# Keys copied to their rows by 0/1 matmuls instead of by DRAM, in a transformer layer's projection

### What does this kernel compute?

```python
q = (x @ Wq.T + bq).reshape(B, S, H, hd).transpose(0, 2, 1, 3)
k = (x @ Wk.T + bk).reshape(B, S, H, hd).transpose(0, 2, 1, 3)
v = (x @ Wv.T + bv).reshape(B, S, H, hd).transpose(0, 2, 1, 3)
q = _apply_rope(q, cos, sin)      # pairs (2i, 2i+1) turned by cos and sin
k = _apply_rope(k, cos, sin)
scores = softmax(einsum('bhqd,bhkd->bhqk', q, k) / sqrt(D))
out = einsum('bhqk,bhkd->bhqd', scores, v)
```

### Which lines change?

k's parts no longer go to DRAM. An item is now q and k of 128 features together, in tiles of 128 x 2 x 512. The products with sin move from GpSimd to DVE. Two items later, PE multiplies the high and the low part of k by a 0/1 matrix (`choose`), which leaves the 48 rows of each head in PSUM, and ACT copies them into `k_all`, adding 1 in the three rows that attention needs as ones (before, two transfers wrote these). The values' bias is added by an fp32r matmul over 128 rows instead of an f32 one over one row. ACT copies values by one instruction for two token tiles, not two. All loops of the projection are unrolled. `q_sb` now exists during the projection, over its weights and x tiles, and three of its four groups for chunk 0 are loaded once the last products are done. In the last unit of attention each step has one Wo matmul from step 6 on, instead of two from step 10 on. The values' tile is laid out by token tile first, then by head group.

```diff
-            def place(c, ft):
-                sp.wait_ge(parts_free[1], 16 + (c * FT + ft + 1) * 16)
-                place_k(sp, parts_dram[1], k_all, c, ft, k_in)
+            for n in range(TOTAL):         
+                c, ft = n // FT, n % FT
+                sp.wait_ge(low_done, n + 1)
+                dst = q_dram.rearrange("a f s -> f a s")[ft * P:(ft + 1) * P]
+                sp.dma_start(dst[:, :, c * CH:(c + 1) * CH], parts[n % 2][:, :, 0].bitcast(F32)).then_inc(q_stored[n % 2], 16)
...
+                if n == TOTAL - 2:
+                    sp.wait_ge(projected, 2 * TOTAL)
+                    sp.wait_ge(v_ready, 2 * NCH)
+                    for b in range(2):
+                        sp.wait_ge(q_stored[b], 16)
+                    for g in range(NG - 1):
+                        place_q(sp, q_dram, q_sb[g], 0, g, q_in[g])
...
+            def spread_k(i):                             # PE
+                pe.wait_ge(low_done, i + 1)
+                if i > 0:
+                    pe.wait_ge(spread_free, JP * i)
+                for a in range(2):
+                    for j in range(JP):                  # JP = 4, ROWS = 32
+                        rows = slice(j * ROWS, (j + 1) * ROWS)
+                        last = pe.matmul(spread[j][:], choose[rows, a], parts[i % 2][rows, a, 1],
+                                         start=(a == 0), stop=(a == 1))
+            for n in range(TOTAL + 2):                   # PE
+                if n < TOTAL:
+                    item_of(n)
+                    values(n // FT, n % FT)
+                if n >= 2:
+                    spread_k(n - 2)
...
+            for n in range(TOTAL + 2):                   # ACT
+                if n < TOTAL:
+                    bias(n)
+                    values(n // FT, n % FT)
+                if n >= 2:
+                    spread_k(n - 2)                      # 4 activations PSUM -> k_all
...
+            def rotate(n):                               # DVE, 128 x 1024 each
+                dve.wait_ge(swapped, n + 1)
+                dve.tensor_tensor(item[n % 2][:], item[n % 2][:], cos, ALU.mult).then_inc(cosine_done, 1)
+                dve.tensor_tensor(pair[:], pair[:], sin, ALU.mult).then_inc(sine_done, 1)
+                dve.wait_ge(cosine_done, n + 1)
+                dve.wait_ge(sine_done, n + 1)
+                dve.tensor_tensor(item[n % 2][:], item[n % 2][:], pair[:], ALU.add).then_inc(rotated, 1)
+            for n in range(TOTAL):                       # DVE
+                swap(n)
+                if n > 0:
+                    low(n - 1)
+                rotate(n)
+                high(n)
+            low(TOTAL - 1)
...
-            load_q(0, 0)                                 # attention, SP
-            place_k(sp, k_parts, k_all, NCH - 1, FT - 1, k_in)
-            for g in range(1, NG):
-                load_q(0, g)
+            load_q(0, NG - 1)
...
-                elif TOK_AT <= kt < TOK_AT + TT:
+                elif TOK_AT <= kt < TOK_AT + TT * FT:
                     tok_first(kt - TOK_AT)
```

More of the change, by code:

```diff
@@ L59 @@
 SLOT = SHIFT_ROW + 3
[L60 to L70, removed]
+PLACES = PAIR * len(Q_PART)
 def place_q(sp, q_parts, q_sb, c, g, done):
@@ L97, in sem @@
             return ctx.enter_context(nc.semaphore(name))
-        RING = 4
+        TOTAL = NCH * FT
+        JP = PAIRS // FT
+        ROWS = PAIR * HD
         w_sb = sb("w_qk", [P, 2, FT, D])
+        xt = [sb(f"xt{p}", [P, FT, CH]) for p in range(2)]
         wv_sb = sb("w_v", [P, FT, D])
         b_sb = sb("b_qk", [P, 2, FT])
-        bv_sb = sb("b_v", [1, D])
-        one_row = sb("one_row", [1, P])
-        xt = [sb(f"xt{p}", [P, FT, CH]) for p in range(2)]
+        bv_parts = sb("b_v_parts", [P, D], F32R)
+        two_rows = sb("two_rows", [P, P], F32R)
         table = [sb(f"table{p}", [P, 2, CH]) for p in range(2)]
[L107 to L110, removed]
+        item = [sb(f"item{b}", [P, 2, CH]) for b in range(2)]
+        pair = sb("pair", [P, 2, CH])
+        lent = k_all[:, JP:, (NCH - 1) * CH:].rearrange("p (a t) s -> p a t s", a=2)
+        parts = [lent, sb("parts", [P, 2, 2, CH], F32R)[:]]
+        choose = sb("choose", [P, 2, P], F32R)
+        ones_rows = sb("ones_rows", [P, 1])
+        ps = [psum(f"ps_{t}", [P, CH]) for t in "qk"]
         psv = [psum(f"ps_v{a}", [P, 2, D]) for a in range(2)]
-        w_in = sem("w_qk_in")
+        spread = [psum(f"ps_spread{j}", [P, CH]) for j in range(JP)]
+        w_in = [sem(f"w_{t}_in") for t in "qk"]
         b_in = sem("b_qk_in")
@@ L125, in project @@
         low_done = sem("low_done")
-        parts_free = [sem(f"parts_free{b}") for b in range(2)]
-        k_in = sem("k_in")
+        q_stored = [sem(f"q_stored{b}") for b in range(2)]
+        spread_ready = sem("spread_ready")
+        spread_free = sem("spread_free")
         v_ready = sem("v_ready")
         v_free = sem("v_free")
-        waited = sem("project_waited")
-        sp_waited = sem("sp_waited")
+        zeros_set = sem("zeros_set")
         ones_set = sem("ones_set")
[L134 to L139, removed]
+        eye_set = sem("eye_set")
+        choose_set = sem("choose_set")
+        bv_set = sem("bv_set")
+        bv_sb = item[1][:, 0, 0:D]
+        eye = item[1][:, 1, 0:P]
+        same = item[1][:, 1, P:P + ROWS]
         block = ctx.enter_context(nc.Block())
@@ L144, in _, with load_x, load_table @@
         def _(sp):
-            def load(p, c):
-                cols = bass.ds(c * CH, CH)
+            def load_x(c):
+                cols, p = slice(c * CH, (c + 1) * CH), c % 2
                 sp.dma_start(xt[p][:], io["xT"].rearrange("(t p) s -> p t s", p=P)[:, :, cols]).then_inc(x_in[p], 16)
+            def load_table(c):
+                cols, p = slice(c * CH, (c + 1) * CH), c % 2
                 for n, name in enumerate(["cos", "sin"]):
                     sp.dma_start(table[p][:, n], io[name][:, cols]).then_inc(table_in[p], 16)
[L151 to L156, removed]
@@ L158, in place @@
-            def place(c, ft):
-                sp.wait_ge(parts_free[1], 16 + (c * FT + ft + 1) * 16)
-                sp.sem_inc(sp_waited, 1)
-                place_k(sp, parts_dram[1], k_all, c, ft, k_in)
[L164 to L173, removed]
@@ L174, in _ @@
-            load(0, 0)
+            sp.dma_start(w_sb[:, 0], io["wqT"].rearrange("(t p) o -> p t o", p=P)).then_inc(w_in[0], 16)
+            load_x(0)
+            load_table(0)
+            sp.dma_start(w_sb[:, 1], io["wkT"].rearrange("(t p) o -> p t o", p=P)).then_inc(w_in[1], 16)
             for n, name in enumerate(["bq", "bk"]):
                 sp.dma_start(b_sb[:, n], io[name]).then_inc(b_in, 16)
-            sp.wait_ge(w_in, 16)
-            sp.dma_start(w_sb[:, 1], io["wkT"].rearrange("(t p) o -> p t o", p=P)).then_inc(w_in, 16)
+            sp.wait_ge(zeros_set, 1)
@@ L180, in _ @@
             sp.dma_start(wv_sb[:], io["wvT"].rearrange("(t p) o -> p t o", p=P)).then_inc(v_weights_in, 16)
[L181 to L195, removed]
@@ L196, in _ @@
-            chunk(NCH - 2)
-            chunk(NCH - 1)
+            for at in (0, ROWS):
+                sp.dma_start(bv_sb[at:at + 1], io["bv"].rearrange("(o d) -> o d", o=1)).then_inc(v_weights_in, 16)
+            load_x(1)
+            load_table(1)
+            for n in range(TOTAL):
[3 more added lines that the diff above has]
+                sp.dma_start(dst[:, :, c * CH:(c + 1) * CH], parts[n % 2][:, :, 0].bitcast(F32)).then_inc(q_stored[n % 2], 16)
+                if ft == 0 and c + 2 < NCH:
+                    sp.wait_ge(v_ready, 2 * c + 2)
+                    sp.wait_ge(projected, (c + 1) * 2 * FT)
+                    load_x(c + 2)
+                if ft == 1 and c + 2 < NCH:
+                    sp.wait_ge(rotated, (c + 1) * FT)
+                    load_table(c + 2)
+                if n == TOTAL - 2:
[5 more added lines that the diff above has]
+                        place_q(sp, q_dram, q_sb[g], 0, g, q_in[g])
@@ L198, in _ @@
             for b in range(2):
-                sp.wait_ge(parts_free[b], 16 + 16 * TOTAL // 2)
-            sp.wait_ge(k_in, 16 * PLACES * (NCH * FT - 1))
+                sp.wait_ge(q_stored[b], 16 * NCH * FT // 2)
         @block.gpsimd
         def _(pool):
-            pool.memset(v_all[:, :, :, :, HD:HD + 1], 1.0).then_inc(ones_set, 1)
[L205 to L215, removed]
+            pool.memset(bv_sb, 0.0).then_inc(zeros_set, 1)
@@ L217, in _, with item_of @@
+            pool.memset(eye, 0.0).then_inc(eye_set, 1)
+            pool.memset(choose[:].bitcast(F32), 0.0).then_inc(choose_set, 1)
+            pool.wait_ge(eye_set, 1)
+            pool.affine_select(out=eye, in_=eye, compare_op=ALU.not_equal, fill=1.0, base=0,
+                               pattern=[[-1, P]], channel_multiplier=1).then_inc(eye_set, 1)
+            pool.memset(v_all[:, :, :, :, HD:HD + 1], 1.0).then_inc(ones_set, 1)
         @block.tensor
         def _(pe):
```

(193 more changed lines are left out.)

22 lines of the change are left out of this document (7 added, 15 removed).

### What did one profiled run look like?

One profiled execution on the slowest core, in us unless ns is written; L12 is line 12 of the kernel. 1 busy time (PEld: TensorE's weight loads), 2 busy tenths in 40 slices (PEclk: granted clock), 3 DMA queues, 4 the chain that ended last, 5 costly groups with the idle time before them and its releaser, 6 DMA issues. The chain is left out here.

```text
span 3480.3 us, 67278 instructions
## 1 busy us (share of the span) xinstructions
PE 3367.1 (97%) x27964; PEld 1533.7 (44%) x27964; DVE 2986.3 (86%) x3188; ACT 2453.8 (71%) x4473; POOL 184.0 (5%) x318
## 2 busy tenths in 40 slices
PE   8669999999999999999999999999999999999998
PEld 3323333333333333333333333333333378888887
DVE  6699999999999999999999999999999145555555
ACT  2108888888888888888888888888888922222222
POOL 3300000000000000000000000000000000000000
PEclk9759999999999999999999999999999999999999
DMA  8920000000000011001000000000002020000000
GB/s 212 223 44 6 19 13 11 26 12 12 13 24 12 11 31 50 12 12 61 12 12 12 25 13 18 12 12 14 11 8 94 9 92 27 26 26 26 26 13 13
DMA packets 60037, 113.78 MB, mean 33 GB/s; under 512 B 11719, under 2 KB 23624, under 8 KB 59560
## 3 DMA queue, kind: packets, MB, share of 16 engines
q1 hardware_dynamic: 53048, 93.83, 9.9%
q0 software_dynamic: 6688, 15.68, 1.6%
HBM read 82.20 MB, written 37.22 MB: 34 GB/s over the span
## 5 line engine op out<-in xcount | busy, mean ns | idle before, releaser
L878 DVE TENSOR_REDUCE group_max<-wide 128x2 f32<-128x1024 f32 x2048 | 2473.3, 1223 | 21.7 <-PE wide L641 14.7
L849 ACT ACTIVATE probs<-scores 128x512 f32<-128x512 f32 x4046 | 2200.2, 598 | 291.9 <-PE scores L771 41.3
L667 PE MATMUL sums<-probs,v_all 128*17 128x256 f32 (+1 forms) x16120 | 1277.7, 389 | 7.8 <-ACT mixed L829 6.9
L771 PE MATMUL scores<-q_sb,k_all 51*128 51x512 f32 x3968 | 988.9, 495 | 6.7 <-ACT probs L849 5.7
L641 PE MATMUL wide<-k_all,q_sb 48*128 48x512 f32 x4096 | 849.9, 411 | 53.8 <-DMA q_sb<-q_parts 27.1
L771 PEld LDWEIGHTS scores<-q_sb,k_all 51*128 51x128 f32 x3968 | 370.6, 183 | 842.5 <-ACT probs L849 829.0
L667 PEld LDWEIGHTS sums<-probs,v_all 128*17 128x17 f32 x16120 | 267.1, 95 | 747.7 <-issue 365.8
L641 PEld LDWEIGHTS wide<-k_all,q_sb 48*128 48x128 f32 x4096 | 397.6, 190 | 92.3 <-DVE group_max L878 63.8
L1213 ACT ACTIVATE whole_hid<-acc,scale 128x512 f32<-128x512 f32 x128 | 84.6, 688 | 286.3 <-PE acc L1103 286.1
L1103 PE MATMUL acc<-hid_a,first_h1T 128*128 128x512 f32 x1024 | 233.5, 389 | 2.2 <-issue 2.2
L1103 PE MATMUL acc<-hid_b,h2T 128*128 128x512 f32 x1024 | 234.9, 390 | 0.0
(11 more groups left out here) (103 smaller groups left out, 1159.6 us busy)
## 6 DMA issues: line engine op xcount, KB each, us to landing
k_all<-k_parts SPq DMA_DIRECT2D x96, 128.0 KB, 5.2
q_sb<-q_parts SPq DMA_DIRECT2D x192, 64.0 KB, 2.6
q_parts<-parts SPq DMA_DIRECT2D x16, 512.0 KB, 5.9
k_parts<-parts SPq DMA_DIRECT2D x16, 512.0 KB, 6.3
heads<-mixed SPq DMA_DIRECT2D x128, 34.0 KB
xt<-in_xT SPq DMA_DIRECT2D x8, 512.0 KB, 6.3
w_words<-in_h1T POOLq DMA_DIRECT2D x32, 128.0 KB, 2.3
w_words<-in_h2T POOLq DMA_DIRECT2D x32, 128.0 KB, 2.3
```

Of the source, the lines that this page charges most:

```text
L667: last = pe.matmul(sums[32 * j:32 * j + HD + 1, cols], v_all[:, g, kt, j], probs[(kt * HG + j) % RING][:, cols], start=(kt == 0 and cols.s ...
L771: pe.matmul(scores[(s + e) % BANKS][:], k_all[rows, g * GP + j, n // HG * P:(n // HG + 1) * P], q_sb[g][rows, j], start=True, stop=True).t ...
L849: act.activation(probs[n % RING][:], bank, ACT.Exp, scale=INV_SCALE)\
L878: dve.reduce_max(group_max[:, n], wide[n % 2][:], AX_X).then_inc(wide_free, 1)
```

### How long did it take before?

| what | value |
|---|---|
| time, median of 3 (lowest to highest) | 3486.33 us (3483.67 to 3487.73) |
| profiled execution: its time, its span | 3482.1 us, 3480.3 us |
| PE, DVE, ACT, POOL busy, share of the span | 97%, 86%, 71%, 5% |
| transfers, 0 to 260 us | share of the 16 DMA engines up to 1.01 (100 to 188 us: 0.83 and more) |
| PE's first score maxima wait for `q_sb` | 27.1 us |
| granted PE clock, 40 to 157 us | 0.85 of 2.4 GHz |
| granted PE clock, 157 to 252 us | 0.50 of 2.4 GHz (1.2 GHz) |
| transfers `k_all<-k_parts` | 96 of 128 KB |
| transfers `k_parts<-parts`, `q_parts<-parts` | 16 of 512 KB each |

### Faster or slower?

The kernel now needs 1.6% less time.

The changed kernel takes 3430.66 us (3430.39 to 3430.87, 4 runs), the kernel before beside it 3485.0 us. The ratio is 0.9839, 95% interval 0.9827 to 0.9851. It is 54 us faster; 3457 us with a range of 3446 to 3469 was forecast, so the direction held and the size did not.

A forecast was written before the change was run, and what follows sets the result against it. Transfers were taken to bound the projection, DVE attention. Without k's trip, 16 items of 7.5 to 8.2 us from about 11 us put the first reduction at about 151 instead of 180.24, 29 us earlier: 3457 us, range 3446 to 3469.

The forecast's parts named there:

- where the gain would appear: Attention: DVE is busy 2422.79 of 2440 us, so bringing its first reduction forward shortens the end nearly one for one.
- the start and the tail: Projection starts at about 11 us; after the last low part at about 139, attention's first reduction comes at about 151.
- that the transfers held the old projection: Old projection, 40 to 157 us: transfers bound it, share 0.99, DVE busy 76.92 of 117 and waiting for stores.
- the period of an item: New projection: DVE or PE bounds each of 16 q and k items at 7.5 to 8.2 us, some 125 us.
- The last low part: End of the projection on DVE: made at about 139 us instead of 164.83.
- PE's four products: Projection, each item on PE: four products of 512 columns at 1.02 us, 4.1 us of about 8.
- the values: Projection, each item on PE: work for the values takes about 2.6 us of about 8.
- the eight 0/1 matmuls: Projection, each item on PE: the 0/1 matmuls take 0.7 to 1.9 us of about 8.
- DVE's 7.4 us: Projection, each item on DVE: shuffle and four tensor-tensor operations 6.3 to 7.0 us, cast 0.8, about 7.4 us.
- The slower way out: Projection: idle PE drops to half clock, items of 12 us, first reduction at about 215, 3521 us; slower: chance 0.03.
- The single Wo matmuls: Last unit of attention: worth 0 to 1 us, their inputs being there in time.

### Why was the prediction wrong in size?

**What set the gain.** The projection ended earlier for two reasons. The larger one: k's way through DRAM went. With that alone taken from the old kernel (its keys were then a constant) it took 3453.49 instead of 3487.74 us, the first reduction of attention moving 32.4 us forward. The smaller one: the engines' schedule, which binds once k's transfers are gone, got shorter: GpSimd's sine products, which stopped DVE, went to DVE. With them put back alone, the new kernel took 3447.48 us instead of 3430.66, and the first reduction came 15.6 us later. The early load of q gives 2.0 us: with it undone the first reduction came that much later (3434.46 us). 32.4, 15.6 and 2.0 make 50.0 of the 52.5 us; what is left was not told apart (q and k in one wide operation, unrolled loops). The split between the sine and the wide operations is not sharp: the 15.6 us were measured in the new schedule, while in the old one the same step would be worth some 12 us (an estimate: 16 times the difference between 2.1 us of DVE held by GpSimd and 1.35 us of sine product on DVE, both from the traces, see below). Taken from the other end, k put back through DRAM in the new kernel cost 34.3 us of the first reduction: 22.5 in the projection, and 11.8 behind it, where k's last transfers stood behind the early loads of q. In the old kernel the same two shares are 26.0 and 6.4, so that the totals are so near is in part chance.

**Right: where the gain would appear.** The forecast was that DVE is full in attention, so that what brings its first reduction forward comes off the end. It moved 52.54 us, the span 51.5. This does not hold to the us: at the start of the second unit, while PE's granted clock was still 0.50, DVE waited for PE, 1.5 us in the kernel before and 1.3 in the new one, but 7.8 in the old kernel without k's transfers, whose profiled span was 24.6 us shorter where its first reduction came 32.4 us earlier.

**Right: the start and the tail.** DVE's first shuffle was put at about 11 us and is at 11.80. From the last low part to the first reduction 12 us were forecast; they are 10.2.

**Right: that the transfers held the old projection.** The 32.4 us show it. The forecast read this off the share of the DMA engines, 0.99, and off DVE's waits for stores. The waits were the better sign, for the share is no measure of how near the transfers are to their limit: the new schedule with k through DRAM again had a share of 1.03 from 40 to 100 us and moved 269 GB/s, where the kernel before moved 239 at a share of 1.00. The Trainium skill, in Perfetto Trace Analysis, Identifying the Most-Contended Engine, warns that the occupancy of 16 engines is misleading for DMA and asks for HBM utilization, a measure of bytes per time, in its place; these two runs agree. Why the same tiles went faster is open: the transfers took longer to land (k's store 6.5 us before, 9.2 and 11.9 us here), so more of them were in flight, but nothing was run to show that this is the cause.

**Wrong: the period of an item, 7.5 to 8.2 us, with PE at about 8 as the one that bounds it.** It is 6.60 us in the mean, and DVE bounds it. The last low part is at 117.5 us instead of 139, 21.5 of the 23.3 us by which the first reduction was missed. 3 of them are not in the period: the forecast's own terms, a start at 11 and 125 us for 16 items, give 136. Both engines' terms were too large, PE's products and in part DVE's for one reason: the durations of instructions were taken for the time that they hold the engine, although the next one starts before the last has ended.

PE's four products were put at 1.02 us each, the length of a row of two records in the trace of before. The next product starts 0.86 us after that row's start, at 145.57 us (kernel before, then kernel after, timelines; the row of 1.02 us starts at 144.71):

```profile
145.57 1.03 PE L242 MATMUL ps_v<-w_v,xt 128*128 128x256 f32 x4
```

```profile
61.63 1.98 PE L212 MATMUL ps_q<-xt,w_qk 128*128 128x512 f32 x4
63.46 1.88 PE L212 MATMUL ps_k<-xt,w_qk 128*128 128x512 f32 x4
65.17 1.03 PE L226 MATMUL ps_v<-w_v,xt 128*128 128x256 f32 x4
...
67.89 1.98 PE L212 MATMUL ps_q<-xt,w_qk 128*128 128x512 f32 x4
```

The clock is not the reason, though it was granted at 0.85 in the mean from 40 to 157 us before: in that row's own stretch, 144 to 146 us, it is 1.00, and a record of such a product has the same median duration, 0.592 us, in both kernels. In the new kernel PE, busy without a break from 61 to 68 us, needs 6.26 us from one item's first matmul to the next: 3.5 us for the four products (forecast 4.1), 2.1 for the values (2.6), 0.7 for the eight 0/1 matmuls (0.7 to 1.9). DVE's 7.4 us were too much as well. The six durations of an item are 6.99 us together, and from start to start they take 6.68: an operation of 1024 columns lasts 1.23 us, but the next one starts 1.13 us after it where it need not wait for its result, and the cast takes 0.62 from start to start, not 0.8.

**Not seen: what the old schedule hid.** The forecast explained the gain by the transfers and counted the sine on DVE only as one more operation. It is one, of 1.35 us an item, but GpSimd's product had cost DVE more: a cast of 512 columns took 1.49 us instead of 0.43, once for q and once for k, 2.1 us together. 12 of the 32 casts in the trace of before took so long; the others came behind a wait for a store, when GpSimd was done. With the transfers gone 31 of 32 did. The transfers alone give 3453 us, near the forecast of 3457; but the forecast was summed from the new schedule, with its wide operations and the sine on DVE. That its sum comes near what the old schedule makes without the transfers (7.96 us for q and k) is chance.

**The slower way out** (PE falling to 1.2 GHz during the projection, 3521 us) did not happen: the clock was 1.00 from 40 to 100 us, PE being busy 59.00 of 60 us. It was 0.78 from 100 to 120 us, when PE ran out of products, and 0.50 behind that, in the wait for attention and in its first maxima. There DVE sets the pace, and the low clock costs the 1.3 us of waiting named above.

**The single Wo matmuls** were forecast at 0 to 1 us of gain; the last unit is 1.6 us longer. One profile each, not tried alone.

### What carries over to other kernels?

When a change removes the bound of a stage, work out the next one with times from start to start, not with durations, and with what the old bound had hidden: four products put at 4.1 us by their durations took 3.5 here. An operation that takes three times what the same shape takes elsewhere (a cast at 1.49 us here, 0.43 there) is a wait in disguise: look at what the neighbour engine does in that moment. And work moved from GpSimd to a full DVE can make DVE faster, where the two stop each other: in the new kernel 1.35 us of sine product on DVE took the place of 2.3 us of standing still (a cosine product of 3.43 us from start to start instead of 1.13).

### What did the runs show of the hardware?

- GpSimd's and DVE's products with inputs in SBUF took turns: 3.40 us for DVE (1.23 alone) behind a product of GpSimd, or 4.30 us for GpSimd behind two of DVE. GpSimd's product of 1024 columns ended 2.2 us after the DVE operation ahead of it in both orders.
- A DMA share of 1.00 and 1.03 went with 239 and 269 GB/s: the share is no measure of how near the transfers are to their limit.
- Eight fp32r matmuls of 32 rows by 512 columns, on four different groups of rows, took 0.66 us together at the full clock (from 60.97 us to the next product's start at 61.63), less than one f32 product of 128 rows by 512 columns (0.88, four in 3.54 us).
- Two records of one f32 product lasted 1.02 us together, but the next product started 0.86 us after them, at the full clock: PE's records overlap, and their lengths don't add up to its time.
- When attention's second unit began, PE's granted clock was still 0.50. Where it came back late (0.61 from 240 to 260 us, in the old kernel without k's transfers), DVE, full elsewhere, was busy 13.27 of 20 us.
